# Gated cross-attention and mixture of experts on 8 cores: a reordered front, rows placed by one-element maxima, eight up-projections inside batch 3

## The chip, the cores and the metric

The kernel runs on all 8 cores of one Trainium2 chip. Each core computes four of the 32 batches and no core waits for another. The metric is the device time of one execution in microseconds, that of the slowest core.

## What is computed

```
x = x + tanh(g_xattn) * attention(layernorm(x), ctx, ctx)      # 16 heads of 8, 56 queries, 1500 keys of width 96
x = x + tanh(g_ffn)   * experts(layernorm(x))                  # 8 experts 128 -> 512 -> 128, the top 2 weighted
# attention: softmax(q k^T / sqrt(8)) v, then Wo;  experts: softmax gates, exact gelu
```

## The kernel before

Each engine has its own instruction stream, and semaphores order them. A core has 224 tokens (two tiles of 112), and four batches. The scores of a batch are computed with the keys on the partitions, in 24 score units: a unit is one group of 125 keys for half of the heads. `units` lists them: batch, then `n` (0: the heads of quads 0 and 1, 1: those of quads 2 and 3), then the key group `t` from 0 to 11. A score unit is two matmuls of the rows of `keys` against `q_quad` (`score_unit`, L1133), one exponential on ScalarE (L740), and later a value unit of four products (`value_unit`, L1148; the trace shows each as two passes), which run in groups of six units ("weigh").

The softmax needs the maximum of each row beforehand. A "max" job multiplies queries and keys another way round on TensorE (L1087), and VectorE reduces it (L797). The twelve or nine partial maxima of a half batch are then negated, reduced, transposed in VectorE, and placed as one more row of `q_quad` ("row": four copies of up to 128 elements on one partition, by VectorE for batch 0 in `place_row`, by ScalarE otherwise).

Keys of 1500 tokens come from three "key" jobs of 500 columns (L1058; from batch 2 on three rounded products, L1064 to L1067). Their high part is rounded by ScalarE or GpSimd, and GpSimd makes the low part `key_l` (`split_low`, L559). SyncE then copies rows of both into `keys` (`copy_key_rows`, L444). A copy of one quad is three transfers (high, low, high). For batch 0 there are 24 such transfers, numbered here 1 to 24 in their order: 1 to 6 carry key groups 0 to 3 of quads 0 and 1, 7 to 12 groups 4 to 7, 13 to 18 groups 8 to 11, and 19 to 24 all groups of quads 2 and 3. The score units that wait for them are unit 0, unit 4, unit 8 and unit 12. ScalarE's queue issues the load of batch 2's context (L731) after the value job (0, 2) of the front.

All that is not a score unit is written out by hand as an order of jobs, which every engine follows for its own part. `FRONT` is the order ahead of unit 0. `WORK` has for each batch 24 strings: the letters of a string are the jobs done after that score unit. The letters are m max, v value projection, k key job, w six value units, r row, c rounding of the context for batches 2 and 3, h an up-projection of one expert for token tile 0, and a, d, p, y, t, l, g, s, b the steps of the output projection, the second normalization and the gates of tile 0. `EARLY` is the number of h jobs. Those that are left (`late`) are done after the last score unit.

After unit 95 come the last six value units, the output projection of tile 1, the down-projections (`second`, L1236) and the up-projections of tile 1 (L1220).

Of the kernel before, what the change touches and what calls it, by code (L numbers as in the profile page):

```python
# [13 lines left out]
P = 128  # L14
# [5 lines left out]
TILES = 2  # L20
# [28 lines left out]
def gated_xattn_moe(nc, x, ctxT_in, key_in, query_in, later_in, W1, W2, out):  # L49
# [30 lines left out]
    EARLY = 7  # L80
# [11 lines left out]
    FRONT_BANKS = {("key", 0, 0): "pv", ("key", 0, 1): "second", ("key", 0, 2): "pv", ("value", 0, 1): "pv",  # L92
                   ("key", 1, 0): "first", ("key", 1, 1): "pv"}
    WARM, WARM_COLS = 6, 208
# [18 lines left out]
    with ExitStack() as stack:  # L113
# [101 lines left out]
        query_w_loaded = sem("query_w_loaded")  # L215
        later_loaded = sem("later_loaded")
# [111 lines left out]
        order = [("key", 0, 0), ("key", 0, 1)] + FRONT  # L328
# [4 lines left out]

        late = list(range(EARLY, NE))

# [159 lines left out]
        def _(pool):  # L495
# [18 lines left out]
            def spread_quads(b):  # L514
# [6 lines left out]
                for g in range(QUADS):  # L521
                    last = nc.gpsimd.tensor_tensor(  # L522
# [4 lines left out]
                last.then_inc(q_quad_ready, 1)  # L527
# [53 lines left out]
            for t in range(TILES):  # L581
                root(0, t)
            pool.wait_ge(query_w_loaded, 16)
            value_ones(0)
            value_ones(1)
# [7 lines left out]
            split_low(0, 2)  # L593
            spread_quads(0)
# [42 lines left out]
        def _(act):  # L637
            act.dma_start(key_w[:], key_in).then_inc(key_w_loaded, 16)
            act.dma_start(query_w[:], query_in).then_inc(query_w_loaded, 16)
# [55 lines left out]
            def do(job):  # L695
# [8 lines left out]
                elif job[0] == "weigh" and GROUP * (job[1] + 1) % STEPS == 0:  # L704
# [9 lines left out]
            key_job(0, 1)  # L714
            act.wait_ge(q_projected, 2)
            nc.scalar.activation(q_full[:, TP:TOK], query_bank(1), ACT.Identity, bias=bq_c
                                 ).then_inc(q_copied[1], 1)
            for t in range(TILES):
                act.wait_ge(q_copied[t], 1)
            nc.scalar.activation(q_round[:], q_full[:], ACT.Copy).then_inc(q_rounded, 1)  # L720
            for job in FRONT:
                if job == ("select",):
# [53 lines left out]
        def _(dve):  # L776
# [229 lines left out]
            for e in late[:-2]:  # L1006
                keep_hidden(0, e)
            finish_acc()
            for e in late[-2:-1]:
                keep_hidden(0, e)  # L1010
            denominators(1)
            normalise(1)
            keep_hidden(0, NE - 1)
# [26 lines left out]
        def _(pe):  # L1040
# [8 lines left out]
            def key_job(b, g):  # L1049
                bank = claim(("key", b, g))  # L1050
                if b == 0:
                    pe.wait_ge(ctx_part[g], 16)
                    if g == 0:
                        pe.wait_ge(ctx_ones_loaded, 32)
# [5 lines left out]
                else:  # L1060
# [6 lines left out]
                    mm(bank[:, 0:CK], wk_h[:], ctx_l[:, i % 2], start=False, stop=True).then_inc(k_projected, 1)  # L1067

# [22 lines left out]
            def value_job(b, g):  # L1091
                bank = claim(("value", b, g))
                if (b, g) == (0, 0):
                    pe.wait_ge(query_w_loaded, 16)
# [212 lines left out]
            for e in late[:-2]:  # L1307
                hidden(0, e)
# [75 lines left out]
```

## Time and profile before

| | us |
|---|---|
| median of 3 timed runs | 134.2 (133.11 to 134.4) |
| the profiled execution | 132.51 |
| its span on the slowest core (core 2) | 130.7 |
| spans of the eight cores | 128.5 to 130.7 |
| TensorE busy, of the span | 122.2 (94%) |
| VectorE, ScalarE, GpSimd busy | 87.6, 88.1, 53.4 |
| chain that ended last: TensorE, SyncE's queue, DMA | 80%, 5%, 5% |

The profile is of one execution. Its device time is 1.8 us longer than the span of its slowest core, and 1.7 us under the median of the timed runs. Times in the rows count from the start of a core's span. A busy time of TensorE is modelled at its end, so that the distance from one matmul's start to the next tells more than its duration.

### The profile page before, as it was taken

Reading aid. Unit: us, or ns where it says so; the run is one execution under the profiler, and the core shown is the slowest. Engines: PE = TensorE matmul, PEld = TensorE weight load, DVE = VectorE, ACT = ScalarE, POOL = GpSimd, SP = SyncE. Lnnn points to the kernel's source line nnn. Section 1 sums busy time; section 2 is a strip of 40 time slices with the busy share of each in tenths; the row PEclk is TensorE's granted clock in tenths of the full one; section 3 lists DMA queues with packets and bytes.
Section 4 is the critical chain, followed back from the end, with each engine's and each line's share of the span. In section 5 each row is a group of like instructions: output and inputs, shape, how many; then the busy total and the mean of one; then the engine's idle time right before and its main releaser. Section 6 shows DMA issues by size and latency. Waiting matters only on the chain.

```text
span 130.7 us, 3795 instructions; the slowest of 8 cores (128.5 to 130.7 us)
## 1 busy us (share of the span) xinstructions
PE 122.2 (94%) x1480; PEld 107.7 (82%) x1480; DVE 87.6 (67%) x200; ACT 88.1 (67%) x195; POOL 53.4 (41%) x70
## 2 busy tenths in 40 slices
PE   5899977699999999999999999999999899999980
PEld 5757936679788898988889898889999799999980
DVE  5839978299898887865856892595753476585440
ACT  3258587498889789998879779988666931178000
POOL 5449687028999969685294010005000012200000
PEclk9999999999999999999999999999999999999997
DMA  4992459995999579968949995890000000000000
GB/s 95 207 250 49 99 89 246 216 198 118 207 225 189 161 145 193 225 147 197 311 150 196 238 206 109 218 380 15 0 0 5 0 0 3 5 18 0 0 0 23
DMA packets 5632, 16.77 MB, mean 128 GB/s; under 512 B 1327, under 2 KB 2956, under 8 KB 5614
## 3 DMA queue, kind: packets, MB, share of 16 engines
q1 hardware_dynamic: 5214, 15.68, 50.2%
q10 hardware_dynamic: 400, 0.85, 2.6%
q8 instruction: 12, 0.20, 0.6%
q14 instruction: 6, 0.05, 0.1%
HBM read 7.15 MB, written 0.11 MB: 56 GB/s over the span
## 4 chain that ended last, share of the span: by engine, by line
PE 80%; SPq 5%; DMA 5%; DVE 4%; issue 1%; POOL 1%; ACT 1%; POOLq 0%
PE work_ps L1133 17%; PE pv_ps L1148 16%; PE work_ps L1087 12%; PE work_ps L1220 11%; PE work_ps L1236 11%; PE misc_ps L1098 5%; SPq L444 5%; DMA keys<-key_h 5%; DVE keys L980 2%; PE misc_ps L1064 1%; PE misc_ps L1067 1%; PE misc_ps L1065 1%; POOL key_l L559 1%; PE misc_ps L1160 1%; PE pv_ps L1058 1%
## 5 line engine op out<-in xcount | busy, mean ns | idle before, releaser
L797 DVE TENSOR_REDUCE part_max<-work_ps 128x1 f32<-128x500 f32 (+1 forms) x78 | 51.9, 710 | 18.0 <-PE work_ps L1087 17.5
L740 ACT ACTIVATE prob_all<-work_ps 125x448 f32<-125x448 f32 x96 | 46.9, 548 | 10.4 <-PE work_ps L1133 9.5
L1133 PEld LDWEIGHTS work_ps<-q_quad,keys 97*125 97x125 f32 x192 | 30.7, 187 | 8.8 <-issue 3.5
L1133 PE MATMUL work_ps<-q_quad,keys 97*125 97x224 f32 x192 | 35.2, 283 | 2.5 <-DMA keys<-key_h 1.8
L1087 PE MATMUL work_ps<-key_h,q_h 128*128 128x500 f32 x84 | 30.6, 412 | 0.0
L1148 PE MATMUL pv_ps<-prob_all,val_gelu 125*17 125x112 f32 x768 | 21.5, 260 | 0.0
L1148 PEld LDWEIGHTS pv_ps<-prob_all,val_gelu 125*17 125x17 f32 x768 | 17.4, 97 | 2.7 <-issue 0.8
L559 POOL TENSOR_TENSOR key_l<-key_full,key_h 128x500 fp32r<-128x500 f32 x12 | 15.0, 1260 | 8.0 <-ACT key_full L654 7.5
L1220 PE MATMUL work_ps<-x2T,w 128*128 128x112 f32 x128 | 16.4, 275 | 0.0
L1087 PEld LDWEIGHTS work_ps<-key_h,q_h 128*128 128x128 f32 x84 | 14.2, 191 | 2.2 <-issue 1.3
L1220 PEld LDWEIGHTS work_ps<-x2T,w 128*128 128x128 f32 x128 | 15.3, 192 | 0.0
L499 POOL TENSOR_TENSOR rstd<-var_eps,minus_half 112x1 f32<-112x1 f32 x4 | 2.2, 550 | 24.0 <-DVE var_eps L782 24.0
L1098 PE MATMUL misc_ps<-query_w,ctx_gelu 97*125 97x128 f32 x88 | 11.4, 272 | 0.0
L1098 PEld LDWEIGHTS misc_ps<-query_w,ctx_gelu 97*125 97x125 f32 x88 | 10.6, 187 | 0.2
L532 POOL TENSOR_TENSOR lexp<-euler,logit 112x8 f32<-112x8 f32 x2 | 3.3, 1650 | 15.9 <-DVE logit L881 15.9
L931 DVE SCALAR_TENSOR_TENSOR x_out<-work_ps,gates_all,x_out 112x128 f32<-112x128 f32 x16 | 5.6, 350 | 6.2 <-PE work_ps L1236 5.8
L522 POOL TENSOR_TENSOR q_quad<-q_mix,query_w 96x224 fp32r<-96x224 f32 x16 | 8.5, 559 | 1.1 <-ACT q_mix L725 1.1
L569 POOL TENSOR_TENSOR ctx_l<-ctx_gelu,ctx_h 97x500 fp32r<-97x500 f32 x6 | 7.5, 1256 | 2.1 <-ACT ctx_h L676 2.1
L547 POOL TENSOR_TENSOR key_h<-key_full,zero 128x500 fp32r<-128x500 f32 x6 | 6.1, 1018 | 5.5 <-ACT key_full L654 5.5
L681 ACT ACTIVATE val_gelu<-misc_ps 125x512 f32<-125x512 f32 x11 | 6.6, 600 | 2.5 <-PE misc_ps L1098 2.4
L1236 PE MATMUL work_ps<-w,ctx_gelu 128*112 128x128 f32 x64 | 8.0, 274 | 0.1
L667 ACT ACTIVATE q_quad<-max_rows 1x128 fp32r<-1x128 f32 (+1 forms) x24 | 7.0, 294 | 1.0 <-DVE max_rows L815 0.6
(121 smaller groups left out, 141.9 us busy)
## 6 DMA issues: line engine op xcount, KB each, us to landing
keys<-key_h SPq DMA_DIRECT2D x28, 187.5 KB, 4.0
w<-W_dram SPq DMA_DIRECT2D x8, 512.0 KB, 8.3
keys<-key_l SPq DMA_DIRECT2D x14, 187.5 KB, 4.1
ctx_gelu<-ctxT_dram SPq DMA_DIRECT2D x2, 562.5 KB, 6.6
keys<-key_h SPq DMA_DIRECT2D x12, 62.5 KB, 2.9
ctx_gelu<-ctxT_dram SPq DMA_DIRECT2D x3, 187.5 KB, 4.4
ctx_gelu<-ctxT_dram ACTq DMA_DIRECT2D x1, 562.5 KB, 6.5
keys<-key_l SPq DMA_DIRECT2D x6, 62.5 KB, 2.7
```

What stands on the lines that cost most here:

```text
L522: last = nc.gpsimd.tensor_tensor(out=q_quad[b % 2][0:3 * QR, g].rearrange("p (h q) -> p h q", q=NQ), in0=q_mix[:, g:g + 1, tokens].to_broa ...
L559: nc.gpsimd.tensor_tensor(out=key_l[b % 2][:, tiles].rearrange("c t p -> c (t p)"), in0=key_full[:, i % NG], in1=key_h[b % 2][:, tiles].re ...
L569: nc.gpsimd.tensor_tensor(out=ctx_l[:, i % 2], in0=ctxT[b % 2][:, GT * g:GT * g + GT].rearrange("c t p -> c (t p)"), in1=ctx_h[:, i % 2].b ...
L667: last = nc.scalar.activation(row_place(b, n, k), row_block(n, k), ACT.Copy)
L740: nc.scalar.activation(prob_of(u), scores_ps[0:KP, u % SB, 0:HALF], ACT.Exp, scale=SCALE).then_inc(exp_done, 1)
L797: nc.vector.reduce_max(part_max[:, m0:m1, g], max_banks(b, i), AX_X).then_inc(max_reduced, 1)
L1087: last = mm(banks[:, m - m0], q_h[b % 2][:].rearrange("p h q -> p (h q)")[:, m * P:(m + 1) * P], key_h[b % 2][:, GT * g:GT * g + GT], star ...
L1098: last = mm(bank[0:KP, t * D:(t + 1) * D], ctxT[b % 2][:, GT * g + t], wv_rows, start=True, stop=True)
L1133: last = mm(scores_ps[0:KP, u % SB, (g % 2) * QN:(g % 2 + 1) * QN], keys[0:KS, b % 2, g, t], q_quad[b % 2][0:KS, g], start=True, stop=True)
L1148: last = mm(pv_ps[VW * j:VW * j + VC, r * PQ:(r + 1) * PQ], val[b % 2][:, t, J * r + j, :], prob_of(u)[:, j * PQ:(j + 1) * PQ], start=(t = ...
L1220: last = mm(bank[:, sl * TP:(sl + 1) * TP], w1[:, e, sl * P:(sl + 1) * P], x2T[:, t * TP:(t + 1) * TP], start=True, stop=True)
L1236: last = mm(second_bank(k), gelu[t][:, e, sl * TP:(sl + 1) * TP], w2[:, e, sl * D:(sl + 1) * D], start=(sl == 0), stop=(sl == SL - 1))
```

## The change

The front's order on TensorE is new. Key job (0, 0) is split into two halves of 250 columns, which stand around the transposition of token tile 0; value job (0, 0) comes ahead of the first max job, key job (0, 1) after it, the selection of the query rows after max 4. The weights of the queries arrive in one transfer and those of the values in another. GpSimd takes the root for tile 1 only after tile 0 is normalized, writes the ones of `val` later (between the third `split_low` and `spread_quads`), and `spread_quads` signals each half, so that units with n = 0 wait for two quads and not for four. `place_row` writes its rows by a maximum over one element. `WORK` is new for all batches, and EARLY is 8, so that no up-projection of tile 0 is left for the time after unit 95; there `second(0)` takes the place of `hidden(0, 7)`.

```diff
-    EARLY = 7
+    EARLY = 8
...
-    FRONT = [("max", 0, 0), ("query", 1), ("max", 0, 1), ("key", 0, 2), ("max", 0, 2), ("value", 0, 0),
-             ("max", 0, 3), ("select",), ("max", 0, 4), ("value", 0, 1), ("max", 0, 5), ("value", 0, 2),
+    FRONT = [("value", 0, 0), ("max", 0, 0), ("key", 0, 1), ("max", 0, 1), ("query", 1), ("max", 0, 2), ("key", 0, 2),
+             ("max", 0, 3), ("value", 0, 1), ("max", 0, 4), ("select",), ("max", 0, 5), ("value", 0, 2),
              ("key", 1, 0), ("row", 0, 0), ("key", 1, 1)]
...
-    WARM, WARM_COLS = 6, 208
+    WARM, WARM_COLS = 6, 192
...
-        ("mm", "vmm", "m", "", "vmm", "m", "kmm", "", "", "rw", "mmmcc", "v", "m", "m", "cmk", "mmwm", "",
-         "mm", "k", "m", "mrmw", "mm", "", "mk"),
-        ("mm", "", "mw", "m", "m", "vm", "mmc", "vcm", "m", "rm", "wm", "mm", "k", "", "cmm", "vmwr", "m",
-         "m", "km", "", "m", "w", "m", "mm"),
-        ("", "km", "", "mw", "", "mm", "a", "wr", "dmm", "m", "", "v", "mm", "m", "pw", "my", "", "mm", "vm",
-         "", "r", "w", "", "vm"),
-        ("m", "m", "w", "m", "m", "t", "m", "m", "rw", "", "lh", "hg", "", "w", "g", "gh", "gg", "h", "h", "",
-         "w", "s", "h", "bh")]
+        ("m", "", "mm", "vm", "m", "", "m", "m", "m", "mw", "mm", "rmkwcm", "m", "", "m", "mcvm", "m", "m",
+         "v", "mmm", "cr", "k", "mmw", "mm"),
+        ("mk", "m", "w", "m", "mk", "", "mrmm", "vmc", "mwm", "", "mcmv", "m", "mm", "ck", "m", "w", "mmm",
+         "", "k", "m", "rm", "mwm", "m", "m"),
+        ("vmm", "", "mkm", "w", "m", "", "am", "wr", "d", "mm", "m", "v", "m", "m", "pw", "m", "", "m", "m",
+         "m", "rw", "", "m", "v"),
+        ("m", "m", "v", "wy", "m", "m", "tm", "w", "lhr", "", "", "hg", "h", "h", "gg", "g", "w", "h", "gh",
+         "hs", "", "", "wb", "h")]
...
-                    last = nc.vector.tensor_copy(row_place(0, n, k), row_block(n, k))
+                    last = nc.vector.reduce_max(row_place(0, n, k),
+                                                row_block(n, k).rearrange("p m (c a) -> p m c a", a=1), AX_X)
...
-                    if n == 0:
-                        pe.wait_ge(q_quad_ready, b + 1)
+                    pe.wait_ge(q_quad_ready, 2 * b + n + 1)
...
             pe.wait_ge(key_w_loaded, 16)
+            first_key_half(0)
             transpose_x(0)
-            keep_warm()
+            first_key_half(1)
             project_queries(0)
-            key_job(0, 0)
             transpose_x(1)
-            key_job(0, 1)
...
             transpose_acc(1)
-            hidden(0, NE - 1)
+            second(0)
             transpose_heads(1)
-            second(0)
             project(1)
```

The new function waits for the context and for its row of ones ahead of its first half:

```
def first_key_half(n):
    half = slice(n * GT // 2, (n + 1) * GT // 2)
    if n == 0:
        claim(("key", 0, 0))
        pe.wait_ge(ctx_part[0], 16)
        pe.wait_ge(ctx_ones_loaded, 32)
    last = mm(bank_of(("key", 0, 0))[:, n * CK // 2:(n + 1) * CK // 2], wk_rows, ctxT[0][:, half], start=True, stop=True)
    if n == 1:
        last.then_inc(k_projected, 1)
```

## Rows read from the trace of the kernel before

**Rows 1.** Chain of waits, core 2: start, us, what
```profile
27.21 0.45 PE work_ps L1087 x2
27.67 0.65 PE work_ps L1133 x6
28.32 1.27 PE pv_ps L1148 x48
30.89 0.88 PE misc_ps L1098 x8
93.18 0.88 PE work_ps L1220 x8
```
**Rows 2.** Timeline of TensorE, core 2: start, us, what, idle before it
```profile
18.96 0.45 PE L1133 MATMUL work_ps<-q_quad,keys 97*125 97x224 f32 x2 [0.70 <-DVE q_quad L822]
23.89 0.48 PE L1133 MATMUL work_ps<-q_quad,keys 97*125 97x224 f32 x2 [1.82 <-DMA keys<-key_h]
31.52 0.46 PE L1133 MATMUL work_ps<-q_quad,keys 97*125 97x224 f32 x2
```
**Rows 3.** The same of core 7: its one matmul wait for DMA
```profile
30.57 0.48 PE L1133 MATMUL work_ps<-q_quad,keys 97*125 97x224 f32 x2 [0.81 <-DMA keys<-key_h]
```
**Rows 4.** Stretch of batch 3 by engine, core 2: length, busy of PE, PEld, DVE, ACT, POOL
```profile
90.00:95.00 5.00, 5.00 (x82) 4.70 (x81) 3.60 (x14) 3.26 (x8) 1.21 (x1) 1.00 0.02 3
```
**Rows 5.** Timeline of the front, core 2, by engine
```profile
5.46 1.04 DVE L787 TENSOR_SCALAR xn<-x_nat,mean_var,rstd 112x128 f32<-112x128 f32 x2
7.77 0.62 DVE L992 TENSOR_TENSOR q_h<-q_full,query_w 128x448 fp32r<-128x448 f32 x1
8.25 0.59 ACT L646 ACTIVATE key_h<-pv_ps 128x500 fp32r<-128x500 f32 x1 [1.42 <-PE pv_ps L1058]
9.62 2.47 POOL L559 TENSOR_TENSOR key_l<-key_full,key_h 128x500 fp32r<-128x500 f32 x2 [0.43 <-ACT key_full L654]
9.72 7.22 DVE L797 TENSOR_REDUCE part_max<-work_ps 128x2 f32<-128x1000 f32 x6 [1.33 <-PE work_ps L1087]
```
**Rows 6.** First row of batch 0, core 2: timeline, then the copy's line by itself
```profile
16.98 0.17 DVE L810 TENSOR_REDUCE neg_max<-part_max 128x4 f32<-128x12 f32 x1
17.09 0.94 POOL L508 TENSOR_TENSOR q_h<-q_full,query_w 128x448 fp32r<-128x448 f32 x1
17.53 1.28 DVE L822 CAST q_quad<-max_rows 1x128 fp32r<-1x128 f32 x4
...
L822 DVE CAST q_quad<-max_rows x8: 220/245/581, 17.5 to 30.0; 1x128 fp32r<-1x128 f32 x4, 1x96 fp32r<-1x96 f32 x4
```
**Rows 7.** Key copies of core 2: first issue, ScalarE's load, landing of 12th
```profile
10.90 0.59 SPq L444 DMA_DIRECT2D keys<-key_h  x1
16.63 0.37 ACTq L731 DMA_DIRECT2D ctx_gelu<-ctxT_dram  x1
17.85 6.00 DMA keys<-key_h
```
**Rows 8.** Time from issue to landing, core 2: copies 1 to 9
```profile
DMA to landing us min/median/max: 2.0/2.0/2.0
```
**Rows 9.** The same of copy 18 alone, issued at 21.8
```profile
DMA to landing us min/median/max: 4.1/4.1/4.1
```
**Rows 10.** Batch 1: last low part; landings of copies issued 33.2, 34.1; unit 24
```profile
28.46 1.26 POOL L559 TENSOR_TENSOR key_l<-key_full,key_h 128x500 fp32r<-128x500 f32 x1 [6.43 <-ACT key_full L654]
...
DMA to landing us min/median/max: 4.6/5.0/5.5
...
42.41 0.37 PE L1133 MATMUL work_ps<-q_quad,keys 97*125 97x224 f32 x2
```
**Rows 11.** Timeline after the last value unit, core 2
```profile
104.34 0.32 PE L1167 MATMUL misc_ps<-key_w,heads 112*128 112x112 f32 x1
105.06 0.27 DVE L851 COPY headsT<-misc_ps 128x112 f32<-128x112 f32 x1
105.38 0.47 PE L1173 MATMUL misc_ps<-later,headsT 128*112 128x128 f32 x2
```

More of the change, by code:

```diff
@@ L215, in gated_xattn_moe @@
         query_w_loaded = sem("query_w_loaded")
+        wv_loaded = sem("wv_loaded")
         later_loaded = sem("later_loaded")
@@ L326, in jobs_after @@
             return steps[units[u][0], u % STEPS]
-        order = [("key", 0, 0), ("key", 0, 1)] + FRONT
+        order = [("key", 0, 0)] + FRONT
         for u in range(len(units)):
@@ L332, in gated_xattn_moe @@
         assert all(order.count(job) == 1 for jobs in kinds.values() for job in jobs)
-        late = list(range(EARLY, NE))
         def rows_of(b):
@@ L521, in spread_quads @@
                 for g in range(QUADS):
-                    last = nc.gpsimd.tensor_tensor(
+                    half = nc.gpsimd.tensor_tensor(
                         out=q_quad[b % 2][0:3 * QR, g].rearrange("p (h q) -> p h q", q=NQ),
@@ L526, in spread_quads @@
                         op=ALU.mult)
-                last.then_inc(q_quad_ready, 1)
+                    if g % 2:
+                        half.then_inc(q_quad_ready, 1)
             def gate_exponentials(t):
@@ L580, in _ @@
             pool.wait_ge(consts_ready, 4)
-            for t in range(TILES):
-                root(0, t)
+            root(0, 0)
+            pool.wait_ge(ln_done[0], 1)
+            root(0, 1)
             pool.wait_ge(query_w_loaded, 16)
-            value_ones(0)
-            value_ones(1)
             pool.wait_ge(q_copied[0], 1)
@@ L593, in _ @@
             split_low(0, 2)
+            value_ones(0)
+            value_ones(1)
             spread_quads(0)
@@ L638, in _ @@
             act.dma_start(key_w[:], key_in).then_inc(key_w_loaded, 16)
-            act.dma_start(query_w[:], query_in).then_inc(query_w_loaded, 16)
+            first, end = QUERY_AT["wv"]
+            act.dma_start(query_w[:, 0:first], query_in[:, 0:first]).then_inc(query_w_loaded, 16)
+            act.dma_start(query_w[:, first:end], query_in[:, first:end]).then_inc(wv_loaded, 16)
             def key_job(b, g):
@@ L713, in _ @@
             key_job(0, 0)
-            key_job(0, 1)
[L715 to L720, printed above, removed]
-            for job in FRONT:
+            for job in FRONT:
+                if job == ("query", 1):
+                    act.wait_ge(q_projected, 2)
+                    nc.scalar.activation(q_full[:, TP:TOK], query_bank(1), ACT.Identity, bias=bq_c
+                                         ).then_inc(q_copied[1], 1)
+                    for t in range(TILES):
+                        act.wait_ge(q_copied[t], 1)
+                    nc.scalar.activation(q_round[:], q_full[:], ACT.Copy).then_inc(q_rounded, 1)
                 if job == ("select",):
@@ L1067, in key_job @@
                     mm(bank[:, 0:CK], wk_h[:], ctx_l[:, i % 2], start=False, stop=True).then_inc(k_projected, 1)
+            def first_key_half(n):
+                half = slice(n * GT // 2, (n + 1) * GT // 2)
+                if n == 0:
+                    claim(("key", 0, 0))
+                    pe.wait_ge(ctx_part[0], 16)
+                    pe.wait_ge(ctx_ones_loaded, 32)
+                last = mm(bank_of(("key", 0, 0))[:, n * CK // 2:(n + 1) * CK // 2], wk_rows, ctxT[0][:, half],
+                          start=True, stop=True)
+                if n == 1:
+                    last.then_inc(k_projected, 1)
             def max_job(b, i):
@@ L1105, in select_quads @@
                 pe.wait_ge(q_split, 1)
-                pe.wait_ge(*read_of(("key", 0, 1)))
+                pe.wait_ge(*read_of(("key", 0, 2)))
                 for g in range(QUADS):
@@ L1241, in keep_warm @@
             def keep_warm():
-                mm(pv_ps[:, 0:WARM_COLS], warm[:, 0:P], warm[:, 0:WARM_COLS], start=True, stop=True)
+                mm(max_ps[:, MB - 1, 0:WARM_COLS], warm[:, 0:P], warm[:, 0:WARM_COLS], start=True, stop=True)
             def transpose_x(t):
```

18 lines of the change are left out of this document (3 added, 15 removed).

## The prediction

> **What bounds the kernel now.** I read the chain of waits first. TensorE holds most of it, and its pieces give the price of each job as the distance to the next piece: a max job 0.23 us (0.45 for two), a score unit 0.22 (0.65 for three), a group of six value units 1.27, a value projection 0.88, an up-projection 0.88 [rows 1]. A product of 500 rounded columns, of which a key job of batch 2 or 3 has three, is taken as a max job, 0.23.
>
> Then TensorE's timeline, for the places where it stands idle. On core 2, the slowest, there are two: 0.70 us ahead of unit 0 for the row that VectorE writes, and 1.82 us ahead of unit 4 for the copied keys [rows 2]. After that nothing. The 7.63 us from unit 4 to unit 12 hold 8 units, 8 m, 2 v, 1 k and 1 w by the old WORK: 1.8 + 1.8 + 1.8 + 0.9 + 1.3 = 7.5, so this stretch is full. In batch 3 TensorE is busy for 5.00 of 5.00 us, with 3.60 on VectorE and 3.26 on ScalarE [rows 4]. A job moved there is paid in full.
>
> Other cores wait less at unit 4, but then wait at unit 12, core 7 by 0.81 us, until 30.57 [rows 3]. Core 2 passes that unit at 31.52 with no wait [rows 2]. So the early part has a series of gates made by the key copies: unit 4 (copy 12), unit 8 (copy 18), unit 12 (copy 24), and what is gained ahead of a gate counts only if the copies come earlier too.
>
> **The front.** The first reduction of VectorE started at 9.72. The query heads it needs were ready at 7.77 + 0.62 = 8.39, the keys only at 8.25 + 0.59 = 8.84 [rows 5]. The reduction followed the keys by 0.88. With the key job done in two halves around the first transposition, the heads come last: 8.39 + 0.88 = 9.27, a gain of 0.45. The two normalizations took 1.04 together, while GpSimd made the second root [rows 5]. Without that overlap the first may be shorter by anything from 0 to half of its 0.52, and tile 1 is later by at most a root, which nothing on this path reads. I take 0.1. So the six reductions (7.22 us, one behind the other) end 0.55 earlier. The low part of the keys on GpSimd (9.62) waited for the same keys: it gains between 0 and 0.6, since GpSimd has its heads to spread before; I take 0.5. The first copy is then issued at 10.4 and not at 10.9 [rows 7].
>
> **The rows.** The four copies of the first row took 1.28 us from 17.53. One took 581 ns, the fastest 220; the slow one started while GpSimd worked on its heads from 17.09 to 18.03, and ended just after [rows 6]. A maximum over one element reads the same 128 elements. Two reductions give its price: 0.17 us for 12 elements [rows 6], 7.22 / 6 = 1.20 for 1000 [rows 5], so 1.05 ns an element, 0.29 us for 128, and 1.16 for four. That is 0.12 less than before, 0.28 more than four unblocked copies. I take 0.1 gained. Row and reductions together: unit 0 can start 0.65 earlier, at 18.3.
>
> The Trainium skill speaks against such a step: VectorE: DVE Perf Modes, Rules for kernel authors, says to expect the plain rate of a reduction and to restructure where one is on a hot path. By that rule the row would be 0.28 us later wherever GpSimd happens to be idle. SBUF — State Buffer (Who interferes with whom) says that a copy in a two-port mode and a GpSimd instruction exclude each other, while a reduction on trn2 never contends; the 581 ns fits that. Both readings act ahead of unit 0, ahead of the gate at unit 4, so the sum is the same by either.
>
> The later `value_ones` puts two short GpSimd memsets ahead of `spread_quads`. The new signal per half gives back two of its four products. Both stand in GpSimd's stream before the six reductions end: nothing. If the cover fails, unit 0 is late by some tenths, ahead of the gate again.
>
> **The gates.** Copies 1 to 9 landed 2.0 us after issue [rows 8]. Copy 12, issued at 17.85, took 6.00, because ScalarE had issued the 562 KB load of batch 2 at 16.63, ahead of it [rows 7]. Copy 18, issued at 21.8, took 4.1, to 25.9 [rows 9]. In the changed front the value job after which ScalarE issues that load stands behind the same number of reductions, so it moves by about as much as the copies do. I take all landings 0.5 earlier: unit 4 at 23.4, copy 18 at 25.4. Bounds: not at all earlier, or (copy 12 ahead of the load) 4 us earlier.
>
> Before unit 4 the new WORK has 4 m and 1 v where the old had 5 m and 1 v. From unit 4 to 8 it has 4 units and 3 m, 0.88 + 0.69 = 1.57, so TensorE is at unit 8 at 25.0 and waits 0.4 for copy 18. From unit 4 to 12 it has one m more, two v fewer and one w more than the old: 7.63 + 0.23 - 1.76 + 1.27 = 7.4. Unit 12 is at 23.4 + 7.4 + 0.4 = 31.2. Behind unit 12 there are still two v more and one w less than before, + 0.49. Core 2 is then at 31.2 + 0.49 = 31.7 against 31.52: **0.2 later**. On core 7 the gate of unit 12 moves from 30.57 to 30.07, and 30.07 + 0.49 = 30.56: **nothing**.
>
> **From unit 12 to unit 95** the sum of the jobs is the same. As the old order leaves no idle time, the new one can't gain there; it can lose. The place to look is batch 1: its last k moves from string 6 to string 11. It starts 1.27 + 0.88 + 0.23 = 2.4 before unit 12, at 28.8, against some 26.2 before, 2.6 later. Its low part on GpSimd started at 28.46, and the sixth copy landed at 34.1 + 4.6 = 38.7 [rows 10]; 2.6 later is 41.3. Unit 24 was at 42.41 [rows 10], and with one m and two three-product keys fewer ahead of it comes at 42.4 + 0.2 - 0.23 - 1.38 = 41.0. The difference, 0.3, is the upper bound of a wait, if the copies take as long as they did behind others; they now find the queues empty. I take 0.
>
> **The end.** The eighth up-projection costs 0.88 in batch 3, at full TensorE. After unit 95 it is gone, and `second(0)` takes its place ahead of the transposed heads (104.34). But `second(0)` then no longer covers VectorE's copy of these heads. Before, that copy was at 105.06, behind the bias of the eighth expert, and the projection at 105.38 [rows 11]. Now it can start at 104.34 + 0.32 + 0.06 = 104.72, ends at 104.99, and the projection starts at 105.07: 0.31 earlier. Net: 0.88 - 0.31 = **0.57 later**. VectorE and ScalarE lose one bias and one wait there, which hides behind the next three `second`. The other bound is 0, if batch 3 had a hole for 0.57 us.
>
> **Sum.** Core 2: 0.2 + 0.57 = 0.8; core 7: 0.6. I take 0.6, since half of the cores are stopped at unit 12 like core 7. Profiled execution: 132.5 + 0.6 = 133.1. It stands 1.7 under the median of the timed runs, so that the forecast for the median is 134.2 + 0.6 = **134.8**.
>
> **Rivals.** (1) The gates open early. If the copies come ahead of the load of batch 2, nothing stops TensorE from unit 0 on: 0.65 + 1.82 = 2.5 gained, less 0.57: 132.3; half of that: 133.4. For it: copies 1 to 9 needed only 2.0 us, and a load issued 1.3 us later than the copies' clock would let copy 12 through. Against it: unit 8 needs copy 18, which can't be issued before 21.3, well inside that load. The Trainium skill (DMA: Bandwidth & Descriptors, Issuing engines are not separate DMA queues) says that transfers of two issuing engines run interleaved on the same 16 DMA engines; the 6.00 us agree with it.
> (2) Slower: TensorE now waits for the context's row of ones ahead of the first transposition. No row shows when it lands; the key job had ended by 8.25 and takes about 0.9, so by 7.3. The normalized tile is there at 6.0. If the ones land at 7.3, half a key job (0.44) and then the transposition follow at 7.8: a front 1.3 later than I have it and all gates with it, 136.1. It decides from a landing after 6.0.
> (3) Slower: the copies of batch 1. If its sixth takes 6.0 us, as copy 12 did, and not 4.6, unit 24 waits 1.7: 136.5.
> (4) The reduction that places the row, or the eighth expert, does nothing measurable: this is inside the forecast.
>
> **Chances.** Forecast (134.2 to 135.3) 0.56, rival 1 0.20, rival 2 0.12, rival 3 0.12. A measurement tells about 1% (1.3 us) from nothing. Faster by over 1%, under 132.9: most of rival 1's better half, 0.16. Slower by over 1%, over 135.5: 0.18. Within: 0.66. The range runs from 133.0 to 136.2, which leaves out the best of rival 1 and the worst of rivals 2 and 3.
>
> **What would show it.** VectorE's first reduction at 9.2; the four rows in 1.1 to 1.2 us; unit 0 near 18.3; a DMA wait at unit 4 that is longer than before and a second one at unit 8; landings of copies 12 and 18 0.5 earlier; unit 24 near 41 with little wait; the last transposition of `acc` 0.9 to 1.1 later than before and the projection 2.1 us behind it, not 2.4. Wrong if unit 4 or 8 is reached without a wait, or if TensorE shows idle time ahead of the first transposition.

## The result, and the profile after

The changed kernel takes 134.37 us in the median (133.07 to 136.35), the kernel before on the same chip 133.62. The ratio is **1.0088, 95% interval 1.0048 to 1.0127**: 1.2 us slower, where 134.8 and 0.6 slower were forecast. That is just inside what the prediction called within 1%. Every kernel here also has executions in a slower state, which the medians and ranges hold and the ratios leave out; the profiled executions of runs 1 and 10 below are of that kind. The profiled execution took 134.33 us, against the 133.1 that the prediction worked out for it. The spans of the cores (to the right of them the mean granted clock of TensorE) show a spread:

```profile
core 0: 129.0 us, clock 1.000
...
core 2: 130.5 us, clock 1.000
...
core 7: 132.3 us, clock 1.000
```

Core 7 is 2.8 longer than before (129.5), core 2 looks 0.2 shorter (130.7). The last is a trap. VectorE's last instruction on core 2, before and after (start, us, what):

```profile
127.07 0.35 DVE L931 SCALAR_TENSOR_TENSOR x_out<-work_ps,gates_all,x_out 112x128 f32<-112x128 f32 x1 [0.52 <-PE work_ps L1236]
```
```profile
128.08 0.35 DVE L935 SCALAR_TENSOR_TENSOR x_out<-work_ps,gates_all,x_out 112x128 f32<-112x128 f32 x1 [0.52 <-PE work_ps L1244]
```

The work ends at 128.43 instead of 127.42, 1.0 later; what follows is only the store of the output, 3.3 us to the end of the span before and 2.1 after. So I compare the cores by the end of this instruction. Before: 127.4 on the slowest core, 126.84 in the median of the eight. After: 130.35 (core 7) and 127.61. The median core is 0.77 later, near the 0.6 to 0.8 that were worked out; the slowest is 2.9 later. So two questions: did the working hold on an ordinary core, step by step, and what is different on core 7?

**The ordinary core.** TensorE's timeline on core 2, at units 0, 4, 8, 12 and 24 (start, us, what, idle before it), answers to [rows 2] and the last of [rows 10]:

```profile
18.80 0.45 PE L1141 MATMUL work_ps<-q_quad,keys 97*125 97x224 f32 x2 [0.57 <-DVE q_quad L825]
...
23.09 0.48 PE L1141 MATMUL work_ps<-q_quad,keys 97*125 97x224 f32 x2 [1.40 <-DMA keys<-key_h]
...
25.44 0.48 PE L1141 MATMUL work_ps<-q_quad,keys 97*125 97x224 f32 x2 [0.52 <-DMA keys<-key_h]
...
31.58 0.38 PE L1141 MATMUL work_ps<-q_quad,keys 97*125 97x224 f32 x2
...
41.15 0.45 PE L1141 MATMUL work_ps<-q_quad,keys 97*125 97x224 f32 x2
```

On this core there is one wait more, at unit 8. Unit 4 comes 0.8 earlier than in [rows 2], but unit 12 0.06 later: the gain ahead of the gates is gone by then. The copies behind these gates answer to [rows 7] and [rows 9]. First ScalarE's load and the copies 12 and 13 in the timeline of issues, then copy 18 in the chain of waits, where its time runs from issue to landing:

```profile
16.59 0.37 ACTq L734 DMA_DIRECT2D ctx_gelu<-ctxT_dram  x1
17.72 1.22 SPq L443 DMA_DIRECT2D keys<-key_h  x2
```
```profile
21.74 3.66 DMA keys<-key_h
```

Copy 18 lands at 21.74 + 3.66 = 25.4. The front that leads there, on VectorE and GpSimd of core 2, answers to [rows 5] and [rows 6]:

```profile
5.61 0.34 DVE L790 TENSOR_SCALAR xn<-x_nat,mean_var,rstd 112x128 f32<-112x128 f32 x1
6.62 0.34 DVE L790 TENSOR_SCALAR xn<-x_nat,mean_var,rstd 112x128 f32<-112x128 f32 x1 [0.67 <-POOL rstd L498]
8.11 0.62 DVE L996 TENSOR_TENSOR q_h<-q_full,query_w 128x448 fp32r<-128x448 f32 x1
9.55 7.35 DVE L800 TENSOR_REDUCE part_max<-work_ps 128x2 f32<-128x1000 f32 x6 [0.82 <-PE work_ps L1096]
17.49 1.16 DVE L825 TENSOR_REDUCE q_quad<-max_rows 1x128 fp32r<-1x128 f32 x4
```

The four rows take 1.16 us, as worked out. Batch 3 (length, then the busy time of PE, PEld, DVE, ACT and POOL) answers to [rows 4], the end to [rows 11]:

```profile
90.00:95.00 5.00, 5.00 (x74) 4.89 (x76) 3.40 (x11) 3.96 (x10) 1.20 (x1) 1.00 0.04 16
```
```profile
104.33 0.65 PE L1168 MATMUL misc_ps<-key_w,acc 128*112 128x128 f32 x4 [0.52 <-DVE acc L833]
104.81 1.04 PE L1244 MATMUL work_ps<-w,ctx_gelu 128*112 128x128 f32 x8
105.71 0.31 PE L1175 MATMUL misc_ps<-key_w,heads 112*128 112x112 f32 x1
106.39 0.47 PE L1181 MATMUL misc_ps<-later,headsT 128*112 128x128 f32 x2 [0.37 <-DVE headsT L855]
```

Projection 106.39 against 105.38: 1.0 later on core 2.

**The late core.** TensorE's timeline of core 7, the first key half and the value job behind it, and then unit 0:

```profile
7.01 1.17 PE L1073 MATMUL pv_ps<-ctx_gelu,key_w 97*128 97x250 f32 x2 [1.50 <-DMA ctx_gelu<-ctxT_dram]
...
9.61 1.94 PE L1107 MATMUL work_ps<-query_w,ctx_gelu 97*125 97x128 f32 x8
...
22.19 0.45 PE L1141 MATMUL work_ps<-q_quad,keys 97*125 97x224 f32 x2 [0.57 <-DVE q_quad L825]
```

The same two jobs on core 0, which did not wait:

```profile
5.30 0.66 PE L1073 MATMUL pv_ps<-ctx_gelu,key_w 97*128 97x250 f32 x2
...
7.28 1.14 PE L1107 MATMUL work_ps<-query_w,ctx_gelu 97*125 97x128 f32 x8
```

Core 7 waits 1.50 us for the context, and then does each job in 1.7 times the time, until some 13 us. I read that as the lower of TensorE's two clock levels. (The page's clock column shows 1.00 there; its records of this core only begin at 13 us. The pace of equal rows tells it.) Its first reduction starts at 12.42 instead of 9.55, unit 0 at 22.19 instead of 18.78, unit 12 at 33.50 instead of 30.57. Six of the eight cores wait there, 0.24 to 1.50 us, and unit 0 is spread from 18.08 to 22.19, where it was 18.77 to 19.27. The length of the wait alone does not set the pace: core 5 waits 1.04 us and then has the full pace, core 6 waits 0.65 us and has the lower one until some 10 us.

What is it that lands late? The part of 187 KB was issued at 1.19 on every core. From issue to landing, core 7:

```profile
DMA to landing us min/median/max: 4.4/4.4/4.4
```

So it was there at 5.6, and TensorE went on at 7.01: on core 7 it must be the context's row of ones, issued behind the part. That is by elimination, since the trace gives no landing for it. Core 5 is alike (part at 5.0, half at 6.43). On cores 4 and 6 the part itself is last (4.9 us on core 6: 6.1, half at 6.17).

**Behind unit 12 every core loses the same.** Core 7 at unit 12, and its last instruction on VectorE:

```profile
33.50 0.38 PE L1141 MATMUL work_ps<-q_quad,keys 97*125 97x224 f32 x2
```
```profile
130.00 0.35 DVE L935 SCALAR_TENSOR_TENSOR x_out<-work_ps,gates_all,x_out 112x128 f32<-112x128 f32 x1 [0.52 <-PE work_ps L1244]
```

From the start of unit 12 to the end of that instruction core 7 takes 130.35 - 33.50 = 96.85 us. Core 2 takes 128.43 - 31.58 = 96.85, and all eight take 96.85 to 96.89. Before, core 2 took 127.42 - 31.52 = 95.90, and all eight took 95.89 to 95.96. So the change costs 0.95 us behind unit 12 on every core, whatever its front. All else is there at unit 12 already: it comes 0.0 to 0.9 us earlier than before on five cores, 0.06 later on core 2, and 1.0 and 2.9 later on cores 6 and 7.

### The profile page after: what moved, and what is told of

It reads as the page before. It is cut to its first block, busy times and chain, and to the rows that moved or that the text cites. A ratio compares the mean times of both kernels' runs of the same rounds, so it can differ in the third digit from the quotient of the medians.

```text
span 132.3 us, 3797 instructions; the slowest of 8 cores (129.0 to 132.3 us)
## 1 busy us (share of the span) xinstructions
PE 124.9 (94%) x1480; PEld 110.2 (83%) x1480; DVE 87.5 (66%) x200; ACT 88.3 (67%) x195; POOL 53.2 (40%) x70
## 4 chain that ended last, share of the span: by engine, by line
PE 79%; SPq 8%; DMA 7%; issue 2%; POOL 1%; DVE 1%; POOLq 0%
PE work_ps L1141 16%; PE pv_ps L1156 15%; PE work_ps L1096 12%; PE work_ps L1228 11%; PE work_ps L1244 11%; SPq L443 7%; PE misc_ps L1107 5%; DMA ctx_gelu<-ctxT_dram 4%; DMA keys<-key_h 3%; PE pv_ps L1073 2%; PE misc_ps L1061 1%; PE misc_ps L1064 1%; PE misc_ps L1062 1%; POOL key_l L559 1%; PE misc_ps L1168 1%
## 5 line engine op out<-in xcount | busy, mean ns | idle before, releaser
L1141 PE MATMUL work_ps<-q_quad,keys 97*125 97x224 f32 x192 | 35.9, 284 | 1.2 <-DMA keys<-key_h 0.7
L1096 PE MATMUL work_ps<-key_h,q_h 128*128 128x500 f32 x84 | 32.2, 422 | 0.0
L1096 PEld LDWEIGHTS work_ps<-key_h,q_h 128*128 128x128 f32 x84 | 15.2, 196 | 2.1 <-issue 1.1
L1107 PE MATMUL misc_ps<-query_w,ctx_gelu 97*125 97x128 f32 x80 | 10.4, 272 | 0.0
L1107 PEld LDWEIGHTS misc_ps<-query_w,ctx_gelu 97*125 97x125 f32 x80 | 9.8, 187 | 0.2
L507 POOL TENSOR_TENSOR q_h<-q_full,query_w 128x448 fp32r<-128x448 f32 x7 | 6.9, 995 | 3.7 <-DVE q_full L991 3.7
L943 DVE TENSOR_TENSOR ctx_gelu<-work_ps,later 128x448 f32<-128x448 f32 x8 | 5.0, 625 | 4.0 <-PE work_ps L1228 3.9
L1244 PEld LDWEIGHTS work_ps<-w,ctx_gelu 128*112 128x112 f32 x64 | 7.3, 177 | 0.2 <-issue 0.2
```

Source lines behind the costliest of these rows:

```text
L507: nc.gpsimd.tensor_tensor(out=q_h[b % 2][:, heads8, :], in0=q_full[:, tokens].rearrange("p (a q) -> p a q", a=1).to_broadcast([P, HEADS // ...
L1096: last = mm(banks[:, m - m0], q_h[b % 2][:].rearrange("p h q -> p (h q)")[:, m * P:(m + 1) * P], key_h[b % 2][:, GT * g:GT * g + GT], star ...
L1107: last = mm(bank[0:KP, t * D:(t + 1) * D], ctxT[b % 2][:, GT * g + t], wv_rows, start=True, stop=True)
L1141: last = mm(scores_ps[0:KP, u % SB, (g % 2) * QN:(g % 2 + 1) * QN], keys[0:KS, b % 2, g, t], q_quad[b % 2][0:KS, g], start=True, stop=True)
L1244: last = mm(second_bank(k), gelu[t][:, e, sl * TP:(sl + 1) * TP], w2[:, e, sl * D:(sl + 1) * D], start=(sl == 0), stop=(sl == SL - 1))
```

## The experiments

Each kernel was timed in five rounds beside the kernel before. Since the slowest of eight cores is the time, the table has three more numbers: the end of VectorE's last instruction in the profiled execution, median and slowest of the eight cores; and, from the clocks listed with the executions that the ratios use, the share of cores with a mean granted clock below 0.992, on which TensorE fell to the lower level for a time (kernel before: 26 of 360 cores, changed kernel: 15 of 112). The share misses a lower level ahead of a core's first clock record: core 7 above is listed at 1.000.

| kernel | ratio (95%) | median core | slowest core | share below 0.992 |
|---|---|---|---|---|
| before | 1 | 126.84 | 127.42 | 7% |
| changed | 1.0088 (1.0048 to 1.0127) | 127.61 | 130.35 | 13% |
| 1 halves later | 1.0096 (1.0060 to 1.0131) | 128.34 | 129.84 | 13% |
| 2 front only | 1.0044 (1.0010 to 1.0077) | 126.96 | 128.48 | 9% |
| 3 order and end only | 1.0094 (1.0057 to 1.0131) | 128.99 | 130.31 | 29% |
| 4 more warm | 1.0154 (1.0114 to 1.0195) | 128.26 | 129.74 | 10% |
| 5 end only | 1.0008 (0.9957 to 1.0059) | 127.37 | 127.93 | 7% |
| 6 order, seven early | 0.9989 (0.9943 to 1.0035) | 127.22 | 128.87 | 16% |
| 7 as 3, holes filled | 1.0060 (1.0023 to 1.0097) | 128.24 | 129.03 | 0% |
| 8 reduction only | 1.0051 (1.0009 to 1.0092) | 127.00 | 129.09 | 15% |
| 9 copies again | 1.0373 (1.0254 to 1.0491) | 132.54 | 132.84 | 100% |
| 10 ones first | 1.0218 (1.0134 to 1.0302) | 130.00 | 133.15 | 43% |
| 11 as 2, ones first | 1.0130 (1.0062 to 1.0199) | 128.10 | 129.81 | 46% |
| 12 as 11, order of 6 | 1.0157 (1.0087 to 1.0228) | 129.51 | 131.33 | 48% |

**1. Halves of the key job later.**

```diff
-            first_key_half(0)
             transpose_x(0)
-            first_key_half(1)
+            keep_warm()
             project_queries(0)
+            first_key_half(0)
+            first_key_half(1)
```

> The changed kernel with both halves of key job (0, 0) moved behind the first transposition and the query projection, so that TensorE waits for the context's row of ones later, as before the change. Theory A (the loss is the new wait ahead of the first transposition, 0.3 to 1.5 us on five of eight cores, and the slow matmuls behind it): the first reduction starts at 9.0 to 10.0 us on every core, no core's unit 0 is later than 19.3, ratio to the kernel before 0.998 to 1.004. Theory B (the loss is the eighth up-projection in batch 3, 0.57 us, and the new WORK): ratio stays at 1.007 to 1.010.

The first reduction is at 9.43 to 9.86 and unit 0 at 18.8 to 19.2 on all cores: the spread is gone. The time isn't: 1.0096. So the wait explains core 7 in that trace, not the whole result. In its place cores 4 and 7 fall to the lower level behind unit 4: 6.8 us from unit 8 to unit 12, 6.1 on the others (runs 3, 4 and 6 show the same fall).

**2 and 3. The front alone; the new order of jobs alone.** The second kernel is the changed one with the old `WORK`, EARLY = 7 and the old end, the third is the kernel before with the new ones.

```diff
-    EARLY = 8
+    EARLY = 7
...
-        ("m", "", "mm", "vm", "m", "", "m", "m", "m", "mw", "mm", "rmkwcm", "m", "", "m", "mcvm", "m", "m",
+        ("mm", "vmm", "m", "", "vmm", "m", "kmm", "", "", "rw", "mmmcc", "v", "m", "m", "cmk", "mmwm", "",
...
```

> The changed front (order, split transfers, reductions for the rows, signals per half) with the old WORK, EARLY = 7 and the old end. Theory A: the scattered front stays, unit 0 between 18 and 22, ratio 1.003 to 1.010. Theory B: without the eighth up-projection inside and the new WORK the kernel is at 0.995 to 1.000.

> The old front with the new WORK, EARLY = 8 and the new end. Theory A: nearly nothing, 1.000 to 1.004, the 0.57 us of the end in part made up by gates that are waited for less. Theory B: 1.005 to 1.009. In the trace of either: from unit 12 to the last transposition of acc 1.3 us more than before, from there to the projection 0.3 us less.

The front alone: 1.0044, inside theory A's range, with the median core only 0.12 later than before. Cores 3 and 5 were late at unit 0 (21.34 and 20.60); core 3 in TensorE's timeline:

```profile
7.43 0.66 PE L1080 MATMUL pv_ps<-ctx_gelu,key_w 97*128 97x250 f32 x2 [2.04 <-DMA ctx_gelu<-ctxT_dram]
```

and here the lower level is on record (10 to 12 us, clock 0.51):

```profile
10.00:12.00 2.00, 2.00 (x9) 1.83 (x9) 0.34 (x1) 0.87 (x2) 2.00 (x2) 0.51 0.14 35
```

The order and the end alone: 1.0094, just past theory B's 1.005 to 1.009, and 29% of the cores below 0.992. Four cores of its trace (0, 2, 5 and 7) show why. Core 5 by stretches (PE busy is the first number after the length, the granted clock stands behind POOL's), then its timeline:

```profile
22.00:24.00 2.00, 0.24 (x2) 0.25 (x3) 0.46 (x1) 0.14 (x1) 0.00 (x0) 0.98 0.77 178
24.00:26.00 2.00, 2.00 (x9) 1.83 (x9) 0.68 (x1) 1.28 (x3) 0.00 (x0) 0.50 0.66 143
```
```profile
23.76 0.63 PE L1128 MATMUL work_ps<-q_quad,keys 97*125 97x224 f32 x2 [2.02 <-DMA keys<-key_h]
24.18 0.65 PE L1082 MATMUL work_ps<-key_h,q_h 128*128 128x500 f32 x1
```

TensorE waits 2.02 us for copy 12 and then works at clock 0.50, the 1.2 GHz level. From unit 4 to unit 12 core 5 needs 9.30 us, core 4, which keeps its clock, 7.83; unit 12 comes at 32.7 to 33.5 on the four, 30.6 to 31.6 on the rest. The new order has less in this stretch before unit 4 (4 m for 5) and a second wait right behind. The four waited 1.44 to 2.02 us at unit 4. Core 1 waited 1.48 and kept its clock, so that the length of the wait alone does not decide it.

**4. More products to warm up** (`WARM, WARM_COLS = 6, 192` to `8, 208` in the changed kernel).

> The changed kernel with 8 warming matmuls of 208 columns and not 6 of 192, so that TensorE works until about 7.2 us and hardly waits for the context. If the price of the wait is the pace behind it (1.2 us for two products of 250 columns and not 0.66), every core has the fast pace, the first reduction is at 10.0 to 10.6 on all cores, the slowest core gains 1.8 and the others lose 1.0: ratio 1.005 to 1.010. If the price is the wait alone, the slowest core stays where it is and the ratio goes to 1.012 or more.

The spread is gone (first reduction 9.42 to 10.01, unit 0 18.66 to 19.24) and the kernel is slower still: unit 0 is where the kernel before has it, so that nothing is left of the front's gain, and two of the eight cores (0 and 3) fall to 0.50 behind unit 4. Of the first expectation the even fronts came, but not the ratio. The two waits that best show how loosely the fall hangs on the wait's length, unit 4 on core 0, which fell, and on core 2, which did not:

```profile
22.87 0.48 PE L1141 MATMUL work_ps<-q_quad,keys 97*125 97x224 f32 x2 [1.15 <-DMA keys<-key_h]
```
```profile
23.50 0.48 PE L1141 MATMUL work_ps<-q_quad,keys 97*125 97x224 f32 x2 [1.94 <-DMA keys<-key_h]
```

**5 and 6. The end and the order, apart.** The fifth puts the eighth up-projection into batch 3 of the old `WORK`, with the new end. The sixth has the new `WORK` with seven, and the old end.

```diff
-         "hg", "", "w", "g", "gh", "gg", "h", "h", "",
+         "hg", "", "w", "g", "gh", "gg", "h", "h", "h",
```

> The old front and the old order, with the eighth up-projection put into string 19 of batch 3 and the new order after unit 95. Prediction's term: the eighth up-projection costs 0.88 us before the last transposition of acc and the projection follows 0.3 sooner, 0.57 us net, ratio 1.003 to 1.006. Rival: batch 3 has room for it, ratio 0.997 to 1.001.

> The old front with the new WORK for all batches but only seven up-projections in it (the last h left out), and the old end. If the new order itself costs by the drop of the clock to half between about 24 and 28 us (seen on 4 of 8 cores with the old front and the new WORK, 1.3 us from unit 8 to unit 12): ratio 1.003 to 1.007, some cores with a granted clock of 0.5 there. If the eighth up-projection was all: 0.998 to 1.002.

The end: 1.0008. The median core is 0.53 later and the projection of core 2 at 105.86, 0.48 later than in [rows 11]: near the 0.57 of the prediction, and too little for the interval of the timed ratio, which by itself would suit the rival. Its row has the wait that the cover was taken from:

```profile
105.86 0.47 PE L1168 MATMUL misc_ps<-later,headsT 128*112 128x128 f32 x2 [0.37 <-DVE headsT L851]
```

The order with seven: 0.9989; the median core is 0.38 later, and core 1 fell to 0.50 behind unit 4. Each alone is inside the noise of the timed runs, while run 3, both together, cost 0.9%. In the traces they add up to 0.9 us; the four cores of run 3 that kept their clock end at 127.4 to 128.4, 1.3 later in their median. Counted from unit 12, as above, the sum closes: run 5 takes 96.44 to 96.51 us to the end of VectorE's last instruction (0.56 more than before in the median of the cores), run 6 96.30 to 96.42 (0.42 more), run 3 96.84 to 96.94 (0.95 more). So the eighth up-projection with the new end costs 0.56 us, and the new order behind unit 12 the other 0.4. Run 2, with neither, takes 95.89 to 95.96 on seven cores; on core 6, whose clock fell behind unit 12, 97.47.

**7. The holes filled.** Run 3 with products that nobody reads, ahead of the waits:

```diff
+                if u == 4:
+                    pe.wait_ge(*read_of(("key", 1, 1)))
+                    fill(3)
+                if u == 8:
+                    fill(1)
```

> The old front with the new WORK, EARLY = 8 and the new end, and matmuls into an unused bank while TensorE waits for key copies: three of 208 columns (about 1.1 us) ahead of unit 4 and one (0.37 us) ahead of unit 8. If idle time there brings the clock down: no core shows a granted clock of 0.5 before 100 us, unit 8 to unit 12 takes 6.1 us on all cores, ratio falls from 1.009 to 1.003 to 1.006. If the drop has another cause: cores with 0.5 remain, and the ratio is 1.009 or more.

Of 96 cores not one is below 0.992. In run 3 it was 23 of 80, and in run 6, which has the same stretch from unit 4 to unit 8 and was timed in the same rounds as this one, 10 of 64. Core 5, the same stretch as above and the fill itself:

```profile
24.00:26.00 2.00, 1.91 (x14) 1.79 (x14) 1.16 (x2) 1.39 (x4) 0.00 (x0) 1.00 0.81 181
```
```profile
21.89 1.22 PE L1299 MATMUL pv_ps<-key_w 128*128 128x208 f32 x6
24.09 0.48 PE L1128 MATMUL work_ps<-q_quad,keys 97*125 97x224 f32 x2 [0.99 <-DMA keys<-key_h]
```

So it is shown that the idle time at units 4 and 8 lets the clock fall, and that products in it prevent the fall. The slowest core's work ends 1.3 us earlier than in run 3; its median core ends with those of run 3 that kept their clock (128.24 and 128.15). The timed ratio is 1.0060 against 1.0094, with intervals that overlap. Six of eight cores of this execution have the long store at the end (3.1 to 3.8 us, not 2.0), and it may not be chance: in the 12 timed executions the span of the median core is 131.25 us in the median, in those of run 3 130.3, though the work of the cores that keep their clock ends alike. Why this kernel's spans are longer stays open.

**8. The reduction alone** (only `place_row` changed, in the kernel before).

> The kernel before with the rows of batch 0 placed by maxima over one element, nothing else. The four rows take 1.16 us and not 1.28, unit 0 starts 0.1 to 0.15 us earlier, and the key copies at units 4 and 12 take it back: ratio 0.998 to 1.002. Rival, a slower reduction on the path: unit 0 later by 0.28 us.

The four rows take 1.16 us here too, and unit 0 is at 18.56 to 19.14, some 0.1 earlier. In the trace the step is what the prediction said; two cores fell to the lower level (6 behind unit 4, 0 behind unit 12) and end 2 us later. Why the timed ratio is 1.0051 and not 1.000 stays open. Such falls may be part of it: 14 of 96 cores here, 14 of 176 of the kernel before in the same rounds, too few to tell.

**9. Copies in place of the reduction, in the changed kernel.**

```diff
-                    last = nc.vector.reduce_max(row_place(0, n, k),
-                                                row_block(n, k).rearrange("p m (c a) -> p m c a", a=1), AX_X)
+                    last = nc.vector.tensor_copy(row_place(0, n, k), row_block(n, k))
```

> The changed kernel with the four rows placed by copies again. The reduction alone in the kernel before gave 1.005 in the timed runs, but unit 0 at 18.6 to 19.1 as in other kernels with that front. If the reduction costs something, this kernel is faster than the changed one by up to 0.5%: 1.004. If it is neutral, as the trace says (1.16 us for the four), this stays at 1.008 to 1.010 with unit 0 where the changed kernel has it, and one of the four copies takes 0.6 us on cores where GpSimd is busy beside it.

This missed wholly: 138.94 us, ratio **1.0373**, and every core of every execution is below clock 0.992. Core 7, the four copies on VectorE, what GpSimd does beside them, and unit 0:

```profile
17.52 5.43 DVE L825 CAST q_quad<-max_rows 1x128 fp32r<-1x128 f32 x4
```
```profile
18.40 0.94 POOL L507 TENSOR_TENSOR q_h<-q_full,query_w 128x448 fp32r<-128x448 f32 x1
19.30 2.43 POOL L559 TENSOR_TENSOR key_l<-key_full,key_h 128x500 fp32r<-128x500 f32 x2
21.69 0.94 POOL L507 TENSOR_TENSOR q_h<-q_full,query_w 128x448 fp32r<-128x448 f32 x1
```
```profile
23.09 0.73 PE L1140 MATMUL work_ps<-q_quad,keys 97*125 97x224 f32 x2 [4.84 <-DVE q_quad L825]
```

The copies by themselves (minimum, median and maximum in ns of all eight of this line):

```profile
L825 DVE CAST q_quad<-max_rows x8: 223/247/4168, 17.5 to 35.1; 1x128 fp32r<-1x128 f32 x4, 1x96 fp32r<-1x96 f32 x4
```

The third, started at 18.5, took 4168 ns and ended at 22.67, just as GpSimd's four instructions in a row were over (21.69 + 0.94 = 22.63); the fourth took 223. In the kernel before the same copies ran into a gap of GpSimd, which had to wait for the keys; its row on core 2:

```profile
18.67 2.47 POOL L559 TENSOR_TENSOR key_l<-key_full,key_h 128x500 fp32r<-128x500 f32 x2 [0.64 <-ACT key_full L654]
```

The new front makes the keys earlier, so the gap is gone, and a copy that starts there is shut out for all that follows. TensorE stands for 4.84 us and then runs at 0.50:

```profile
22.00:24.00 2.00, 0.91 (x3) 0.92 (x4) 0.93 (x2) 0.14 (x1) 0.62 (x1) 0.50 1.01 226
```

The Trainium skill (SBUF — State Buffer, Who interferes with whom) says that of a copy in a two-port mode and a GpSimd instruction the second to come is blocked for the whole instruction of the first, while a reduction on trn2 never contends. The trace agrees on the reduction (four in 1.16 us beside the same GpSimd work) and on the block; in its length they differ, here it lasted over four instructions.

**10. The rows of ones first.** In the changed kernel, right behind x:

```diff
             sp.dma_start(x_nat[:], x).then_inc(x_loaded, 16)
+            load_ctx_ones(0)
+            load_ctx_ones(1)
...
-                if g == 0:
-                    for k in range(2):
-                        load_ctx_ones(k)
```

> The changed kernel with one edit: SyncE issues the two rows of ones of the context right behind x, ahead of the context's first part, where the changed kernel issues them behind that part. In the profile of the changed kernel TensorE waited for a DMA ahead of its first key half on six cores, up to 1.50 us (core 7, to 7.01), and worked at half pace behind the longest waits. If the rows of ones are what lands last (my second rival as it stands), the wait is gone on most cores, the first reduction starts at 8.9 to 9.5 on all of them and the ratio falls from 1.009 to about 1.004, which is the eighth up-projection alone. If it is the context's first part of 187 KB itself, each rows' transfer in front of it makes it later: waits of 0 to 1.5 us as before or 0.1 to 0.3 longer, the scatter of unit 0 (18.1 to 22.2) stays, and the ratio stays at 1.007 to 1.012.

Ratio 1.0218: neither theory. All cores wait now, to 6.82 to 7.43. Core 7, its half and the landing of the part, issued at 1.98:

```profile
7.43 0.66 PE L1072 MATMUL pv_ps<-ctx_gelu,key_w 97*128 97x250 f32 x2 [1.95 <-issue]
```
```profile
DMA to landing us min/median/max: 5.4/5.4/5.4
```

1.98 + 5.4 = 7.4: now the part is last. It is issued 0.6 to 0.8 later and takes 4.8 to 5.4 us where it took 3.2 to 4.9. So either transfer, put second, is late. That a wait for both at 5.3 comes too early is what is shown, and not that the ones are at fault.

**11 and 12. The front with ones first, old order; and the new order with seven.** Edits as in 2, 6 and 10.

> The kernel before with the new front and the reduction as row placement, its own order of jobs, seven early up-projections and its own end, and with the rows of ones issued right behind x. The same kernel without that last edit was at 1.004. If the rows of ones are what the first key half waits for, this is at 0.997 to 1.000, with unit 0 at 18.1 to 18.3 on all cores and unit 12 where it was (30.6 to 31.5). If the context's part is what is late, it stays at 1.003 to 1.006.

> The same as the last, with the new order of jobs but seven early up-projections: all of the change without the eighth. The new order alone with seven was at 0.999. If the eighth up-projection is what costs (0.5 us in each core's trace) and the rest is neutral, this is at 0.997 to 1.001. If the thin stretch at units 4 to 8 is what costs, through the granted clock, it is at 1.003 to 1.006, with one to three cores at clock 0.98 and granted clock 0.5 at 24 to 29 us.

1.0130 and 1.0157, outside all that was expected. Both bear the late part, like run 10 (first halves at 6.4 to 8.5), and so their ratios say nothing of the eighth up-projection. Their traces do: from unit 12 to the end of the work run 12 takes 96.30 to 96.38 us and run 10, with the eighth, 96.83 to 96.88; run 11, with the old order, 95.89 to 95.96. In the three traces nine of the ten cores below 0.992 are so by the lower level in the front.

No kernel here beats the kernel before by more than its interval. The nearest is run 6.

## Why the prediction came out as it did

The time (134.8 for 134.37) and the sign of the working held; two of its terms did not, and part of the cost was in neither. That the time came so near is partly luck. It was added to 134.2 for the kernel before, which took 133.62 beside the changed one, and the loss is 1.2 us, not 0.6.

**Held.** The rows: 1.16 us. Copy 18 landed at 25.4, as said. On core 2 the waits at units 4 and 8 are there, 1.40 and 0.52 (0.4 forecast); but the first was to be longer than before, and it is shorter (1.82). Unit 24 at 41.15 without a wait (41.0). From unit 12 to the transposition of `acc` core 2 took 104.33 - 31.58 = 72.75 us, before 71.43: 1.32 more, against 0.49 + 0.88 = 1.37. From there to the projection 2.06 instead of 2.43: 0.37 given back, against 0.31. So behind unit 12 the working has 0.49 + 0.57 = 1.06, and all eight cores show 0.95. Rival 3 didn't happen. Rival 1 didn't either: the copies stayed behind the load.

**What failed ahead of unit 12.** The working had unit 12 0.3 us earlier on core 2 and 0.5 earlier on core 7. It is 0.06 and 2.93 later there, and 0.2 earlier in the median of the eight. Its own signs of being wrong came as well: unit 8 is reached with no wait in the trace on cores 0, 1, 3 and 5, unit 4 on core 7, and TensorE stands idle ahead of the first transposition on six cores. Half of the cores were to be stopped at unit 12 like core 7; in the changed kernel none is. So the 0.77 of the median core is the sum of a part that held (0.95 for 1.06) and one that did not (0.2 gained for 0.5), and only the sum looks as worked out.

**Mis-sized, the front.** The first reduction was to start at 9.2, unit 0 at 18.3. Measured: 8.85 to 12.42, and 18.08 to 22.19. Where TensorE has no wait and full pace (core 0: 8.91 and 18.15) the front even gains a bit more than worked out. But the term was one number for eight cores. Rival 2 names the mechanism, TensorE waiting for the context's ones ahead of the first transposition, at 0.12 for the whole program. It came true on cores 5 and 7 of the profiled execution, and the slowest core is the time. It was also priced too low: it counted the wait, a front 1.3 later than the working has it, and not the lower level that TensorE then works at. Core 7's unit 0 is at 22.19, 3.9 later than the 18.3 worked out and 3.4 later than before. The transposition used to stand ahead of the wait and `keep_warm` filled the time behind it; the change took away both.

**Mis-sized, the stretch from unit 4 to unit 12.** Without its waits it was worked out at 7.4 us. Units 4 to 8 took 25.44 - 0.52 - 23.09 = 1.83 for 1.57, units 8 to 12 31.58 - 25.44 = 6.14 for 5.8: 8.0 in all. So unit 12 of core 2 is at 31.58 and not at 31.2, and core 2 1.0 later at the end, not 0.8. And left out altogether was what the clock can do behind the longer waits at unit 4: it fell to 0.50 on four of eight cores in run 3, behind 1.44 to 2.02 us, and with the holes filled on none. The profiled execution of the changed kernel has no such fall between units 4 and 12 (unit 8 to unit 12 takes 6.1 us on all cores); it can only be part of the timed loss.

**Mis-sized, the reduction.** I booked it as 0.1 gained and found it "ahead of the gate again". In the kernel before that is right (run 8). In the changed front it is worth some 4 us at unit 0, because without it a copy is shut out by GpSimd. The prediction had the 581 ns row and the rule that fits it, but priced the copy with the old GpSimd stream beside it, 0.64 us gap included, though the same change closes that gap. It touched only what the kernel would be without the reduction, and not the sum. Two small sums of the prediction are off and enter nothing: 1.8 + 1.8 + 1.8 + 0.9 + 1.3 is 7.6, and half of rival 1's gain leads to 133.5.

**How the 1.2 us split, and what stays open.** In the profiled execution the ordinary core has 0.95 behind unit 12 (the eighth up-projection with the end 0.56, the order 0.4) less 0.2 gained ahead of it. The listed spans of the timed executions bear this out. In the 14 that the ratio uses, the median core's span is 130.2 us in the median and the slowest core's 132.05; for the kernel before, timed beside the other runs, they are 129.2 to 129.5 and 130.7 to 131.0. So most of the loss, some 0.75, is on every core, and some 0.3 is what the slowest core has beyond that. In 5 of the 14 the slowest core is one below clock 0.992, in the other 9 it is not; how many of those had a late front can't be read, since only profiled executions show it. Open is also why the parts cost more than the whole: 1.0044 (run 2) and 1.0094 (run 3) for 1.0088. The intervals are wide enough to allow it, and do not explain it.

## What to carry to other kernels

- On eight cores a wait that moves ahead of TensorE's first work must be judged by the core where the transfer lands last, and with the clock that TensorE has after it; a mean or one core's trace understates it.
- When spans scatter, compare cores from a point behind the last gate. Here 95.9 us became 96.85 on all eight cores, a clean 0.95, where spans and timed ratios left the same cost inside the noise (run 5).
- A short VectorE copy on the path is only as short as GpSimd's next gap. When an edit makes GpSimd's inputs earlier, look for such copies first, or write them as a reduction.
- Work taken out of a stretch that ends at a transfer is not gained there, and can cost: look at what TensorE's clock does behind the longer wait.

## What the runs showed of the hardware

- A copy of 128 elements, normally 223 ns, was held for 4168 ns by four GpSimd instructions in a row, to 0.04 us after the last.
- The granted clock fell to 0.50 behind waits of TensorE of 1.15 us (run 4, core 0), 1.44 and 2.02 us (run 3, cores 2 and 5) and in one of 4.8 us (run 9, all cores). It stayed behind 1.48 us (run 3, core 1), 1.52 us (run 8, core 3) and 1.94 us (run 4, core 2). With the waits cut to 0.99 us or less by idle products (run 7) it fell on no core.
- Two transfers of one row each, put ahead of one of 187 KB, made it land 0.6 to 2.8 us later (cores 6 and 0; run 10 against the changed kernel, one execution each), of which its later issue explains 0.8 at most.
- The store of the output took 2.0 us from VectorE's last instruction to the end of the span on all eight cores in seven of fourteen profiled executions, and 3.0 to 3.8 us on two to six cores in the other seven, the kernel before among them. Two spans that differ by 1.3 us can hold the same work.
